# Two chunks at a time in a cross-attention: the order of transposes, value products and scores

## The chip, the core and the metric

The kernel runs on one core of one Trainium2 chip. Its time is the device time of one execution, in microseconds (us), given as the median of several runs. A profile of one execution shows what each engine did: TensorE (PE; its weight loads, which overlap it, are PEld), VectorE (DVE), ScalarE (ACT), GpSimd (POOL) and SyncE (SP), which issues transfers.

## The reference

Three residual blocks on x (2 batches, 256 tokens, 512 wide): a cross-attention on a context of 4096 tokens, a self-attention, and a mixture of experts. The change is in the first:

```python
q = (text_hidden @ Wq).reshape(B, T_text, 16, 128).transpose(0, 2, 1, 3)
k = (vision_tokens @ Wk).reshape(B, T_vis, 8, 128).transpose(0, 2, 1, 3)
v = (vision_tokens @ Wv).reshape(B, T_vis, 8, 128).transpose(0, 2, 1, 3)
k, v = jnp.repeat(k, 2, axis=1), jnp.repeat(v, 2, axis=1)
scores = jnp.einsum('bhtd,bhsd->bhts', q, k) / scale
scores = jnp.where(mask, scores, -jnp.inf)
attn = jax.nn.softmax(scores, axis=-1)
out = jnp.einsum('bhts,bhsd->bhtd', attn, v)
return out.transpose(0, 2, 1, 3).reshape(B, T_text, 2048) @ Wo
```

Each of the 8 key and value heads serves two query heads.

## The kernel before

The cross-attention works in 16 units: 2 batches with 8 key heads each. A unit's scores are 4 tiles (2 query heads, 2 token tiles of 128 rows) by 4096 context positions. The context is cut into 8 blocks of 512 columns (`SB`), and each block into 4 chunks of 128 (`NC`), so 32 chunks (`SCH`).

Every product is made from split operands: a high part (rounded to fp32r, by ScalarE) and a low part (what is left, by VectorE or GpSimd), with three matmuls (low by high, high by low, high by high). So the scores of one tile and block (`score`) are three 128x512 matmuls, and so is the value product of a chunk (`pv`); a block's keys (`keys_make`) and a chunk's values for four heads (`values_make`) are six.

For the value product the probabilities have to be turned. `turn(u, k)` transposes chunk k for the four tiles into one of three PSUM buffers (`tp`, `PT = 3`) with four transposes. ScalarE copies the buffer to its high part (`pt_high`, L688, tile `pth`), VectorE subtracts to get the low part (`pt_low`, L861, tile `ptl`), and `pv(u, k)` multiplies both with the values and adds up in the bank `ov`. `pv` runs two chunks behind `turn` (`LAG = 2`). A buffer's reuse is guarded at three places: `turn(u, k)` waits for the low part of chunk k-3 (L1086), `pt_high` waits for the value product of chunk k-3 (L687), and `pv` waits for its low part.

While unit u is turned and multiplied, unit u+1's scores are made beside it, so TensorE's order in a group (`group`, from L1119) is written out by hand: for each block n and each chunk t, a turn, a score of the block before (n-1), and a value product. Block n = 0 has no scores yet: there the first three key blocks and the query's low part are made. Behind blocks 1 to 5 comes one more key block. The scores and keys go through a ring of four PSUM banks (`ring`); VectorE reads a score out with the mask and the running maximum (`scores_out`, L871). ScalarE also takes the exponentials of unit u, piece by piece beside the chunks (`exp_ahead`).

Three places differ. Units 0 and 8 start a batch and have no projection of the unit before. Unit 7 has no scores beside it, since the next batch's values must come first: `first_part(1)` makes the value products of batch 1 for four heads (from chunk 12 on, `V_LAG`) beside its chunks. Unit 15 is the last and has neither.

The semaphores and the fixed order of each engine's instructions are all that sets the time; there is no scheduler.

Of the kernel before, what the change touches and what calls it, by code (L numbers as in the profile page):

```python
# [21 lines left out]
SCH = S // P  # L22
# [310 lines left out]
def cross(nc, ctx_in, mask, wk, wv, wo, q_dram, v_dram, attn_w, X, ident, prob, more, w_hi, w_lo, q_out, q_stored, ctx0, kh, kl, norm):  # L333
# [62 lines left out]
    with ExitStack() as ctx:  # L396
# [449 lines left out]
        def _(v):  # L846
# [92 lines left out]
            def first_part(b):  # L939
                u = b * HKV - 1  # L940
                R = first_base(b)
                for n in range(SB + V_LAG[b]):
# [4 lines left out]
                    for q in range(NC):  # L947
# [5 lines left out]
                        if b and n < SB:  # L953
                            pt_low(u, n * NC + q)
                        if n >= V_LAG[b]:
                            k = (n - V_LAG[b]) * NC + q
                            values_out(b, k, k)
                        if q == 1 and CTX_LAG[b] <= n < SB + CTX_LAG[b]:
                            context_low(b, n - CTX_LAG[b])
# [11 lines left out]
            def group(b, u, R, op, pv):  # L971
# [16 lines left out]
                for n in range(SB):  # L988
                    for t in range(NC):
                        if pv:  # L990
                            pt_low(u, n * NC + t)
                            if n == 0 and t == KEYS_BESIDE:
# [4 lines left out]
                        else:  # L997
# [39 lines left out]
        def _(pe):  # L1037
# [63 lines left out]
            def first_part(b):  # L1101
# [4 lines left out]
                for n in range(SB + V_LAG[b]):  # L1106
                    for q in range(NC):
                        k = n * NC + q
                        if b and n < SB:
                            turn(u, k)  # L1110
                        if n >= V_LAG[b]:
                            i = k - V_LAG[b] * NC
                            values_make(b, i, 0, i)
                        if b and LAG <= k < SCH + LAG:
                            pv(u, k - LAG)
# [3 lines left out]
            def group(b, u, R, op, pv_too):  # L1119
# [6 lines left out]
                if not pv_too:  # L1126
                    keys_make(R, 2, op)
                for n in range(SB):
                    for t in range(NC):
                        k = n * NC + t  # L1130
                        if pv_too:
                            turn(u, k)
                            if n == 0 and t == KEYS_BESIDE:
                                keys_make(R, 2, op)
                            if n == 1 and t == 0:
                                pe.wait_ge(s["q_lo"], q_count(b, u + 1))
                            if n >= 1:
                                score(R, n - 1, t, op)
                            if k >= LAG:
                                pv(u, k - LAG)  # L1140
                        else:
                            if k == 0:
                                pe.wait_ge(s["q_lo"], q_count(b, u + 1))
                            score(R, n, t, op)
                    if pv_too and 1 <= n <= SB - 3:
# [1103 lines left out]
```

## Time and profile before

| what | value |
|---|---|
| median of the runs | 1958.21 us (3 runs, 1956.75 to 1962.43) |
| span of the profiled execution, first to last instruction | 1954.8 us |
| busy, share of the span | TensorE 97%, VectorE 56%, ScalarE 50%, GpSimd 17% |
| mean granted clock of TensorE | 0.993 |
| 512 score low parts `ptl`, VectorE | 352.4 us, 689 ns each |
| 504 high parts `pth`, ScalarE | 301.5 us, 599 ns each |
| 2048 transposes, TensorE | 195.2 us and 195.8 us |

The profiled execution's own time was not measured apart from its span; the runs' median lies 3.4 us above it. A matmul's recorded duration is longer than its step, because matmuls are pipelined: the next one starts before the one ahead has ended. Steps are read from start to start. The granted clock is given as a share of 2.4 GHz; it has a second level at 1.2 GHz, which is 0.5.

### The profile page before, as it was taken

How to read it: one execution, taken by the hardware profiler on the slowest of the kernel's cores; microseconds unless marked ns; L12 is line 12 of the kernel's file. 1: busy time of each engine (PE TensorE's matmuls, PEld its weight loads, DVE VectorE, ACT ScalarE, POOL GpSimd, SP SyncE). 2: the span in 40 equal slices, each digit the busy share in tenths (PEclk: the TensorE clock that was granted, in tenths of full speed). 3: DMA queues.
4: the chain of work that ended last, by engine and by line, in shares of the span. 5: the costliest groups of instructions: out<-in, count | busy, mean ns of one | idle time of the engine just before them, and what ended most of it. 6: DMA issues, size and time to landing. Idle time of an engine off the chain costs nothing. (4 is left out here: it accounts for less than half of the span.)

```text
span 1954.8 us, 32112 instructions
## 1 busy us (share of the span) xinstructions
PE 1903.1 (97%) x10494; PEld 1595.7 (82%) x10494; DVE 1096.9 (56%) x2447; ACT 977.7 (50%) x2079; POOL 330.1 (17%) x241
## 2 busy tenths in 40 slices
PE   9999999999999989999999999999897999999998
PEld 6787888888888868878888888887765688999997
DVE  3567677677677665676677676676656530000003
ACT  3204676676676573055765775765745441121111
POOL 0300211211211113002112112112552300000001
PEclk9999999999999999999999999999999999999998
DMA  7651111111111146601111111111300907677552
GB/s 245 215 194 44 39 52 41 40 43 40 51 33 38 43 128 199 201 20 52 33 46 48 35 46 46 32 38 43 97 33 23 347 6 268 225 265 263 188 189 67
DMA packets 123281, 198.12 MB, mean 101 GB/s; under 512 B 12741, under 2 KB 62021, under 8 KB 119104
## 3 DMA queue, kind: packets, MB, share of 16 engines
q1 hardware_dynamic: 119040, 188.59, 29.0%
q10 hardware_dynamic: 2880, 4.55, 0.7%
q0 software_dynamic: 1280, 3.93, 0.6%
q8 instruction: 47, 0.77, 0.2%
q14 instruction: 34, 0.28, 0.0%
HBM read 151.50 MB, written 45.81 MB: 101 GB/s over the span
## 5 line engine op out<-in xcount | busy, mean ns | idle before, releaser
L861 DVE TENSOR_TENSOR crs_ptl<-crs_tp,crs_pth 128x512 fp32r<-128x512 f32 x512 | 352.4, 689 | 178.6 <-ACT crs_pth L688 177.9
L688 ACT ACTIVATE crs_pth<-crs_tp 128x512 fp32r<-128x512 f32 x504 | 301.5, 599 | 244.1 <-PE crs_tp L1088 240.8
L606 POOL TENSOR_TENSOR crs_vl<-crs_vraw,crs_vh 128x512 fp32r<-128x512 f32 x128 | 164.9, 1288 | 1070.9 <-ACT crs_vh L695 1070.8
L1079 PE MATMUL crs_ring<-crs_kh,crs_ql 128*128 128x512 f32 x512 | 234.2, 457 | 0.3 <-DVE crs_kl L865 0.3
L1098 PE MATMUL crs_ov<-crs_ptl,crs_vh 128*128 128x512 f32 x512 | 209.5, 409 | 9.2 <-DVE crs_ptl L861 7.0
L1079 PE MATMUL crs_ring<-crs_kh,crs_qh 128*128 128x512 f32 x512 | 202.3, 395 | 0.0
L1098 PE MATMUL crs_ov<-crs_pth,crs_vh 128*128 128x512 f32 x512 | 202.3, 395 | 0.0
L1079 PE MATMUL crs_ring<-crs_kl,crs_qh 128*128 128x512 f32 x512 | 201.4, 393 | 0.0
L1098 PE MATMUL crs_ov<-crs_pth,crs_vl 128*128 128x512 f32 x512 | 199.1, 389 | 0.0
L1088 PEld LDWEIGHTS crs_tp<-all_ident,crs_prob 128*128 128x128 f32 x1024 | 143.0, 140 | 68.7 <-ACT crs_more L677 4.2
L1088 PE MATMUL crs_tp<-all_ident,crs_prob 128*128 128x128 f32 x1024 | 195.2, 272 | 3.4 <-ACT crs_more L677 3.4
L677 ACT ACTIVATE crs_prob<-crs_prob,crs_nmax 128x512 f32<-128x512 f32 (+1 forms) x192 | 166.3, 867 | 63.2 <-DVE crs_nmax L876 63.2
L1088 PE MATMUL crs_tp<-all_ident,crs_more 128*128 128x128 f32 x1024 | 195.8, 273 | 0.0
L871 DVE CUSTOM_DVE_ANT_0 crs_more<-crs_ring,crs_maskb 128x512 f32<-128x512 f32 x256 | 172.6, 682 | 0.0
L871 DVE CUSTOM_DVE_ANT_0 crs_prob<-crs_ring,crs_maskb 128x512 f32<-128x512 f32 x256 | 172.4, 682 | 0.2 <-DVE attn_norm_ln_rstd L119 0.2
L677 ACT ACTIVATE crs_more<-crs_more,crs_nmax 128x512 f32<-128x512 f32 (+1 forms) x192 | 165.9, 864 | 0.0
L1894 DVE TENSOR_SCALAR ex_yT<-moe_bank,moe_b_cols 128x160 f32<-128x160 f32 x32 | 10.8, 378 | 272.6 <-PE moe_bank L2172 272.6
L865 DVE TENSOR_TENSOR crs_kl<-crs_ring,crs_kh 128x512 fp32r<-128x512 f32 x128 | 88.4, 691 | 132.1 <-ACT crs_kh L699 132.1
L1985 ACT ACTIVATE ex_hT<-moe_bank,moe_b_cols 128x160 f32<-128x160 f32 x128 | 43.4, 390 | 235.8 <-PE moe_bank L2148 235.8
L2148 PE MATMUL moe_bank<-moe_bufT,moe_w 128*128 128x160 f32 x1024 | 145.5, 302 | 0.7 <-ACT moe_bufT L1980 0.7
L2148 PEld LDWEIGHTS moe_bank<-moe_bufT,moe_w 128*128 128x128 f32 x1024 | 141.6, 192 | 2.8 <-issue 1.0
L1088 PEld LDWEIGHTS crs_tp<-all_ident,crs_more 128*128 128x128 f32 x1024 | 127.7, 141 | 0.0
(284 smaller groups left out, 3334.6 us busy)
## 6 DMA issues: line engine op xcount, KB each, us to landing
moe_w<-in_L_ffn_w SPq DMA_DIRECT2D x48, 1024.0 KB, 12.3
v_scratch<-crs_more SPq DMA_DIRECT2D x64, 512.0 KB, 2.9
crs_vraw<-v_scratch SPq DMA_DIRECT2D x128, 256.0 KB, 2.8
ex_w<-in_L_ffn_w SPq DMA_DIRECT2D x16, 1024.0 KB, 13.5
crs_prob<-in_ctx SPq DMA_DIRECT2D x16, 512.0 KB, 4.7
crs_wo<-in_L_xattn_Wo SPq DMA_DIRECT2D x16, 512.0 KB, 4.1
moe_w<-in_L_ffn_sw SPq DMA_DIRECT2D x8, 1024.0 KB, 13.7
qry_wq<-in_L_xattn_Wq SPq DMA_DIRECT2D x16, 256.0 KB, 4.0
```

Source lines behind the costliest of these rows:

```text
L606: nc.gpsimd.tensor_tensor(vl[:, n % VR, :, :], vraw[:, :, :], vh[:, n % VR, :, :].bitcast(F32), ALU.subtract).then_inc(s["v_lo"], 1)
L677: act.activation(w, w, ACT.Exp, bias=nmax[:, t:t + 1], accum_out=rs[:, t, PIECE_OF[n]:PIECE_OF[n] + 1]).then_inc(s["p_ready"], 1)
L688: act.activation(pth[:, k % PT, :], tp[k % PT][:, :], ACT.Copy).then_inc(s["pt_hi"], 1)
L861: v.tensor_tensor(ptl[:, k % PT, :], tp[k % PT][:, :], pth[:, k % PT, :].bitcast(F32), ALU.subtract).then_inc(s["pt_lo"], 1)
L865: v.tensor_tensor(kl[:, n % KR, :], ring[k_at(n, op) % RING][:, :], kh[:, n % KR, :].bitcast(F32), ALU.subtract).then_inc(s["ring_free"], 1)
L871: v.tensor_tensor_reduce(probs(t, n * BANK, (n + 1) * BANK), ring[at % RING][:, :], maskb[:, n * BANK:(n + 1) * BANK], op0=ALU.add, op1=AL ...
L1079: m = pe.matmul(ring[at % RING][:, :], a[:, t // RT, rows], w[:, n % KR, :], start=i == 0, stop=i == 2)
L1088: m = pe.transpose(tp[k % PT][:, t * P:(t + 1) * P], probs(t, k * P, (k + 1) * P), ident[:, :])
L1098: m = pe.matmul(ov[:, :], a[:, k // NC % VR, k % NC, :], w[:, k % PT, :], start=k == 0 and i == 0, stop=k == SCH - 1 and i == 2)
L1894: m = v.tensor_scalar(yT[:, c, :], y_ps[c // 2][:, c % 2 * SL:(c % 2 + 1) * SL], b_cols[:, bass.ds(e * KC + c, 1)], None, ALU.add)
L1985: m = act.activation(hT[:, 2 * n + q, :], h_ps[n % 2][:, q * SL:(q + 1) * SL], ACT.Gelu, bias=b1_cols[:, bass.ds(e * FC + (2 * n + q), 1)])
L2148: m = pe.matmul(h_ps[n % 2][:, q * SL:(q + 1) * SL], w1[i][:, c, fc * P:(fc + 1) * P], bufT[:, i, c, :], start=c == 0, stop=c == KC - 1)
```

## The change

Wherever TensorE went turn, score, value product for one chunk, it now takes two chunks: two turns, then two value products, then two scores (or two products for the values of batch 1). VectorE's order follows: two low parts, then two scores read out. The computation and the number of instructions stay as they are. ScalarE's, GpSimd's and SyncE's order is not touched.

```diff
@@ VectorE, group
-                        if pv:
+                        if pv and t % 2 == 0:
                             pt_low(u, n * NC + t)
-                            if n == 0 and t == KEYS_BESIDE:
+                            pt_low(u, n * NC + t + 1)
+                            if n == 0 and t == 0:
                                 query_low(b, u + 1)
                                 keys_low(b, R, u + 1, 2, op)
                             if n >= 1:
                                 scores_out(R, n - 1, t, op)
-                        else:
+                                scores_out(R, n - 1, t + 1, op)
+                        elif not pv:
@@ TensorE, first_part
+                for k in range(0, SCH + V_LAG[b] * NC, 2):
+                    if b and k < SCH:
+                        turn(u, k)
+                        turn(u, k + 1)
+                    if b and LAG <= k < SCH + LAG:
+                        pv(u, k - LAG)
+                        pv(u, k + 1 - LAG)
+                    if k >= V_LAG[b] * NC:
+                        i = k - V_LAG[b] * NC
+                        values_make(b, i, 0, i)
+                        values_make(b, i + 1, 0, i + 1)
@@ TensorE, group
                 for n in range(SB):
-                    for t in range(NC):
+                    for t in range(0, NC, 2):
                         k = n * NC + t
+                        turn(u, k)
+                        turn(u, k + 1)
+                        if k == 0:
+                            keys_make(R, 2, op)
+                        if n == 1 and t == 0:
+                            pe.wait_ge(s["q_lo"], q_count(b, u + 1))
+                        if k >= LAG:
+                            pv(u, k - LAG)
+                            pv(u, k + 1 - LAG)
+                        if n >= 1:
+                            score(R, n - 1, t, op)
+                            score(R, n - 1, t + 1, op)
@@ TensorE, the last unit
-            for k in range(SCH + LAG):
+            for k in range(0, SCH + LAG, 2):
                 if k < SCH:
                     turn(u, k)
+                    turn(u, k + 1)
                 if k >= LAG:
                     pv(u, k - LAG)
+                    pv(u, k + 1 - LAG)
```

VectorE's `first_part` changes in the same way. The order as it is built shows what stands in a row. First TensorE at chunks 4 and 5 of unit 0, where block 1 starts (`crs_tp` are the transposes' buffers, `crs_ring` the scores' banks, `crs_ov` the value product), before:

```order
L1088 MATMUL crs_tp1<-all_ident,crs_prob 128x128 x2
L1088 MATMUL crs_tp1<-all_ident,crs_more 128x128 x2
L1079 MATMUL crs_ring3<-crs_kh,crs_ql 128x512
L1079 MATMUL crs_ring3<-crs_kl,crs_qh 128x512
L1079 MATMUL crs_ring3<-crs_kh,crs_qh 128x512
L1098 MATMUL crs_ov<-crs_ptl,crs_vh 128x512
L1098 MATMUL crs_ov<-crs_pth,crs_vl 128x512
L1098 MATMUL crs_ov<-crs_pth,crs_vh 128x512
L1088 MATMUL crs_tp2<-all_ident,crs_prob 128x128 x2
L1088 MATMUL crs_tp2<-all_ident,crs_more 128x128 x2
```

and now:

```order
L1092 MATMUL crs_tp1<-all_ident,crs_prob 128x128 x2
L1092 MATMUL crs_tp1<-all_ident,crs_more 128x128 x2
L1092 MATMUL crs_tp2<-all_ident,crs_prob 128x128 x2
L1092 MATMUL crs_tp2<-all_ident,crs_more 128x128 x2
L1102 MATMUL crs_ov<-crs_ptl,crs_vh 128x512
L1102 MATMUL crs_ov<-crs_pth,crs_vl 128x512
L1102 MATMUL crs_ov<-crs_pth,crs_vh 128x512
```

Chunk 5's transposes into `crs_tp2`, which chunk 2 held, moved ahead of the score and of chunk 2's value product.

VectorE at the same place, from the query's low part on (`crs_ql`; `crs_kl` is a key's low part, the ISA rows are scores read out), before:

```order
L901 TENSOR_TENSOR crs_ql<-crs_qf,crs_qh 128x512
L865 TENSOR_TENSOR crs_kl<-crs_ring2,crs_kh 128x512
L861 TENSOR_TENSOR crs_ptl<-crs_tp2,crs_pth 128x512
L861 TENSOR_TENSOR crs_ptl<-crs_tp0,crs_pth 128x512
L861 TENSOR_TENSOR crs_ptl<-crs_tp1,crs_pth 128x512
L871 ISA crs_prob,crs_mx<-crs_ring3,crs_maskb 128x512
L871 ISA crs_mx 128x1
L861 TENSOR_TENSOR crs_ptl<-crs_tp2,crs_pth 128x512
```

and now:

```order
L901 TENSOR_TENSOR crs_ql<-crs_qf,crs_qh 128x512
L865 TENSOR_TENSOR crs_kl<-crs_ring2,crs_kh 128x512
L861 TENSOR_TENSOR crs_ptl<-crs_tp2,crs_pth 128x512
L861 TENSOR_TENSOR crs_ptl<-crs_tp0,crs_pth 128x512
L861 TENSOR_TENSOR crs_ptl<-crs_tp1,crs_pth 128x512
L861 TENSOR_TENSOR crs_ptl<-crs_tp2,crs_pth 128x512
L871 ISA crs_prob,crs_mx<-crs_ring3,crs_maskb 128x512
```

The low part of chunk 5 moved ahead of the first score; what stands ahead of chunk 2's low part (the third row) stayed.

TensorE in unit 7 at chunks 12 and 13, where the value products of batch 1 start (L1060, L1064 after the change), before:

```order
L1088 MATMUL crs_tp0<-all_ident,crs_prob 128x128 x2
L1088 MATMUL crs_tp0<-all_ident,crs_more 128x128 x2
L1060 MATMUL crs_ring0<-crs_kh,all_w_lo 128x512 x2
L1060 MATMUL crs_ring0<-crs_kl,all_w_hi 128x512 x2
L1060 MATMUL crs_ring0<-crs_kh,all_w_hi 128x512 x2
L1098 MATMUL crs_ov<-crs_ptl,crs_vh 128x512
L1098 MATMUL crs_ov<-crs_pth,crs_vl 128x512
L1098 MATMUL crs_ov<-crs_pth,crs_vh 128x512
L1088 MATMUL crs_tp1<-all_ident,crs_prob 128x128 x2
```

and now:

```order
L1092 MATMUL crs_tp0<-all_ident,crs_prob 128x128 x2
L1092 MATMUL crs_tp0<-all_ident,crs_more 128x128 x2
L1092 MATMUL crs_tp1<-all_ident,crs_prob 128x128 x2
L1092 MATMUL crs_tp1<-all_ident,crs_more 128x128 x2
L1102 MATMUL crs_ov<-crs_ptl,crs_vh 128x512
L1102 MATMUL crs_ov<-crs_pth,crs_vl 128x512
L1102 MATMUL crs_ov<-crs_pth,crs_vh 128x512
```

The value products of batch 1 moved behind chunk 13's transposes and two value products of unit 7.

## Rows read from the trace of the kernel before

**Rows 1.** The page's busy times, and one stretch of the loop by engines.

```profile
PE 1903.1 (97%) x10494; PEld 1595.7 (82%) x10494; DVE 1096.9 (56%) x2447; ACT 977.7 (50%) x2079; POOL 330.1 (17%) x241
...
core 0: us, PE busy (x) PEld busy (x) DVE busy (x) ACT busy (x) POOL busy (x), PEclk, DMA share, GB/s
...
450.00:500.00 50.00, 50.00 (x264) 41.38 (x263) 35.99 (x81) 35.22 (x75) 8.45 (x7) 1.00 0.15 45
```

**Rows 2.** Timeline (start, us, engine, line): the first transposes of two neighbouring loop chunks.

```profile
599.97 0.38 PE L1088 MATMUL crs_tp<-all_ident,crs_prob 128*128 128x128 f32 x2
...
601.80 0.38 PE L1088 MATMUL crs_tp<-all_ident,crs_prob 128*128 128x128 f32 x2
```

**Rows 3.** Timeline, TensorE, start of unit 6: chunks 0 and 1, keys, chunk 2.

```profile
620.51 0.38 PE L1088 MATMUL crs_tp<-all_ident,crs_prob 128*128 128x128 f32 x2
...
621.16 0.38 PE L1088 MATMUL crs_tp<-all_ident,crs_more 128*128 128x128 f32 x2
621.30 0.71 PE L1068 MATMUL crs_ring<-all_w_hi,crs_wl 128*128 128x512 f32 x2
...
622.77 0.38 PE L1088 MATMUL crs_tp<-all_ident,crs_prob 128*128 128x128 f32 x2
...
623.90 0.38 PE L1088 MATMUL crs_tp<-all_ident,crs_prob 128*128 128x128 f32 x2
```

**Rows 4.** Timeline, TensorE: twelve score matmuls alone; a chunk with keys behind it.

```profile
156.49 0.39 PE L1079 MATMUL crs_ring<-crs_kh,crs_ql 128*128 128x512 f32 x1
...
159.21 0.39 PE L1068 MATMUL crs_ring<-all_w_hi,crs_wl 128*128 128x512 f32 x1
...
196.90 0.38 PE L1088 MATMUL crs_tp<-all_ident,crs_prob 128*128 128x128 f32 x2
...
200.11 0.38 PE L1088 MATMUL crs_tp<-all_ident,crs_prob 128*128 128x128 f32 x2
```

**Rows 5.** Timeline: chunks 4 and 5 of unit 6, then of unit 14.

```profile
624.79 0.68 DVE L865 TENSOR_TENSOR crs_kl<-crs_ring,crs_kh 128x512 fp32r<-128x512 f32 x1
...
625.03 0.38 PE L1088 MATMUL crs_tp<-all_ident,crs_prob 128*128 128x128 f32 x2
...
625.39 0.68 DVE L861 TENSOR_TENSOR crs_ptl<-crs_tp,crs_pth 128x512 fp32r<-128x512 f32 x1
...
626.17 0.46 PE L1098 MATMUL crs_ov<-crs_ptl,crs_vh 128*128 128x512 f32 x1
...
626.92 0.38 PE L1088 MATMUL crs_tp<-all_ident,crs_prob 128*128 128x128 f32 x2
...
1303.18 0.38 PE L1088 MATMUL crs_tp<-all_ident,crs_prob 128*128 128x128 f32 x2
...
1303.54 0.68 DVE L861 TENSOR_TENSOR crs_ptl<-crs_tp,crs_pth 128x512 fp32r<-128x512 f32 x1
```

**Rows 6.** Timeline, unit 7: the first value products of batch 1 beside chunks 12 and 13.

```profile
710.77 0.71 PE L1060 MATMUL crs_ring<-crs_kh,all_w_lo 128*128 128x512 f32 x2
...
711.43 1.47 DVE L861 TENSOR_TENSOR crs_ptl<-crs_tp,crs_pth 128x512 fp32r<-128x512 f32 x2
...
712.23 0.43 PE L1098 MATMUL crs_ov<-crs_ptl,crs_vh 128*128 128x512 f32 x1
...
712.97 0.38 PE L1088 MATMUL crs_tp<-all_ident,crs_prob 128*128 128x128 f32 x2
...
715.50 0.38 PE L1088 MATMUL crs_tp<-all_ident,crs_prob 128*128 128x128 f32 x2
```

**Rows 7.** Groups of instructions: a score's first and last matmul (busy us, mean ns).

```profile
L1079 PE MATMUL crs_ring<-crs_kh,crs_ql 128*128 128x512 f32 x512 | 234.2, 457 | 0.3 <-DVE crs_kl L865 0.3
...
L1079 PE MATMUL crs_ring<-crs_kh,crs_qh 128*128 128x512 f32 x512 | 202.3, 395 | 0.0
```

**Rows 8.** The stretch in which the granted clock fell, and its timeline in unit 8.

```profile
850.00:900.00 50.00, 47.96 (x241) 39.15 (x240) 34.27 (x84) 38.14 (x78) 9.48 (x7) 0.97 0.12 35
...
864.19 1.10 PE L1068 MATMUL crs_ring<-all_w_hi,crs_wl 128*128 128x512 f32 x2
...
866.80 0.63 PE L1088 MATMUL crs_tp<-all_ident,crs_prob 128*128 128x128 f32 x2
```

More of the change, by code:

```diff
@@ L952, in first_part @@
                                 values_weight_low(b, 1)
-                        if b and n < SB:
+                        if b and n < SB and q % 2 == 0:
                             pt_low(u, n * NC + q)
-                        if n >= V_LAG[b]:
+                            pt_low(u, n * NC + q + 1)
+                        if n >= V_LAG[b] and q % 2 == 0:
                             k = (n - V_LAG[b]) * NC + q
                             values_out(b, k, k)
+                            values_out(b, k + 1, k + 1)
                         if q == 1 and CTX_LAG[b] <= n < SB + CTX_LAG[b]:
@@ L1105, in first_part @@
                         project(first_base(b), t, t, u - 1)
[L1106 to L1115, printed above, removed]
+                for k in range(0, SCH + V_LAG[b] * NC, 2):
[9 more added lines that the diff above has]
+                        values_make(b, i + 1, 0, i + 1)
                 for k in range(SCH):
@@ L1127, in group @@
                     keys_make(R, 2, op)
+                    pe.wait_ge(s["q_lo"], q_count(b, u + 1))
+                    for n in range(SB):
+                        for t in range(NC):
+                            score(R, n, t, op)
+                        if n <= SB - 4:
+                            keys_make(R, n + 3, op)
+                    return
                 for n in range(SB):
-                    for t in range(NC):
+                    for t in range(0, NC, 2):
                         k = n * NC + t
[L1131 to L1144, printed above, removed]
@@ L1145, in group @@
-                    if pv_too and 1 <= n <= SB - 3:
-                        keys_make(R, n + 2, op)
-                    if not pv_too and n <= SB - 4:
-                        keys_make(R, n + 3, op)
-                if pv_too:
-                    for t in range(NC):
-                        score(R, SB - 1, t, op)
-                    for k in range(SCH - LAG, SCH):
-                        pv(u, k)
+                        turn(u, k)
+                        turn(u, k + 1)
+                        if k == 0:
+                            keys_make(R, 2, op)
@@ new lines, in group @@
+                        if n == 1 and t == 0:
+                            pe.wait_ge(s["q_lo"], q_count(b, u + 1))
+                        if k >= LAG:
[4 more added lines that the diff above has]
+                            score(R, n - 1, t + 1, op)
+                    if 1 <= n <= SB - 3:
+                        keys_make(R, n + 2, op)
+                for t in range(NC):
+                    score(R, SB - 1, t, op)
@@ L1155, in _ @@
+                for k in range(SCH - LAG, SCH):
+                    pv(u, k)
             for b in range(B):
```

## Prediction

> **What bounds the kernel now.** I read the page first, then busy time by stretches, then the timeline of one unit. TensorE is busy 97% of the span [rows 1]. The change touches the cross-attention alone, which runs from about 185 to 1416 us. Inside its loops the stretch shown has TensorE busy for the whole 50.00 us, at the full clock, with VectorE at 35.99 and ScalarE at 35.22 [rows 1]. So the limit there is TensorE's own order: time is won only where its steps come closer together, and every new wait of TensorE is lost for good, because nothing later in the loop has slack to give back.
>
> Two steps of TensorE make the sum. A transpose costs 0.108 us from start to start (six in the 0.65 us from 620.51 to 621.16) [rows 3]. A 128x512 matmul in a long run of its kind costs 0.227 us (twelve in the 2.72 us from 156.49 to 159.21) [rows 4]. A loop chunk, four transposes (4T) and six matmuls (6M), would be 4 x 0.108 + 6 x 0.227 = 1.79 us, and takes 1.83 [rows 2]. The excess of 0.04 us is all that a better order of the same steps can reach.
>
> **What the pairs give back.** Where does that excess sit? Four shapes of the old order tell:
> - 4T + 3M (622.77 to 623.90) takes 1.13 us against 1.11 plain: 0.02 over [rows 3];
> - 4T + 6M takes 1.83 against 1.79: 0.04 over [rows 2];
> - 4T + 12M (196.90 to 200.11, the chunk that a key product follows) takes 3.21 against 3.15: 0.06 over [rows 4];
> - 8T + 6M (620.51 to 622.77, two chunks turned in a row at a unit's start) takes 2.26 against 2.23: 0.03 over [rows 3].
>
> The last is the new form, already in the old trace: twice the transposes do not cost more than four do. The excess grows with the matmuls behind them and flattens out. A pair of chunks was 2 x 0.04 = 0.075 over (unrounded 0.037 each) and becomes 8T + 12M, about 0.057 over as 4T + 12M is: 0.017 us less. A pair with a key product behind it was 0.037 + 0.057 and becomes about 0.057: 0.037 less. One unit has 9 pairs of the first kind and 5 of the second from chunk 4 on: 9 x 0.017 + 5 x 0.037 = 0.34 us. Fourteen units have scores beside them (units 0 to 6 and 8 to 14): **-4.7 us**. In the stretch where unit 7 shares TensorE with the value products of batch 1, a chunk is 4T + 9M, 2.53 us (712.97 to 715.50) against 2.47 plain; ten pairs save about 0.06 each: **-0.6 us**. Bounds of both together: 0, if the excess goes with the count of matmuls whatever the order, and about -11, if 8T + 12M had only the 0.03 of the 8T + 6M row (9 x 0.045 + 5 x 0.065 = 0.73 a unit, times 14, and 0.9). I stay near the lower end, since the 4T + 12M row has the same number of matmuls in a row as the new form.
>
> **What the pairs make TensorE wait for.** There are three buffers for the transposed chunks. The transposes of chunk k+1 write the buffer of chunk k-2, and so wait until VectorE has made the low part of k-2 (ptl). Before, chunk k's transposes were followed by a score, then by the value product of k-2, and only then by those of k+1. Now k+1 follows k at once: the same ptl is asked for one score (0.7 us) earlier. In the steady loop ptl(k-2) is done more than a pair earlier, and this costs nothing. At a unit's start it is not. There ScalarE has the exponentials, the high parts of the query and of a key ahead of the high part of chunk 2, and VectorE has the query's and the key's low parts (the key's at 624.79) ahead of ptl(2), which starts at 625.39 and takes 0.68, to 626.07 [rows 5]. None of this waits for the steps that are moved, so it stays where it is. Chunk 4's transposes start at 625.03. In the old order the value product of chunk 2 came at 626.17, where the score had brought TensorE anyway: from chunk 4 to chunk 5 (626.92) it took 1.89 against 1.83, so 0.06 was lost. In the new order chunk 5's transposes are due at 625.03 + 0.43 = 625.46 and can start at 626.17 at the earliest, if I give the signal the 0.10 that this row shows: a wait of 0.71, **0.65 more than before**. Unit 14 has the same picture (chunk 4 at 1303.18, ptl(2) from 1303.54) [rows 5]: 1303.54 + 0.68 + 0.10 - 1303.18 - 0.43 = 0.71. Fourteen units: 14 x 0.65 = **+9.1 us**. Bounds: 0.61 without any signal time (+7.7 in all), 0.71 with the old 0.06 not recovered (+9.9).
>
> Behind the waiting transposes are queued the value products of chunks 2 and 3 and two scores; who waits for these is ScalarE (buffer of chunk 5) and VectorE (the scores). I carried the row times on to chunk 13: the next asked-for parts are ready by 0.5 us or more, so it stays one wait per unit. VectorE's order also becomes two low parts, then two scores. The second low part needs ScalarE's second high part, so the scores of a pair are read later, but the ring of four banks covers two scores, and VectorE's 14 us of idle time in 50 [rows 1] cover its queue. The same steps are issued, no DMA moves, and SP and POOL keep their order.
>
> **The stretch of unit 7.** For its first twelve chunks ScalarE sets the pace, and pairs change nothing. At chunks 12 and 13 they do: ptl(10) and ptl(11) run from 711.43, so ptl(10) is done at about 712.12. Before, TensorE did a value product of batch 1 (710.77 to 712.23) in that time [rows 6]. Now chunk 13's transposes come first and wait: they start at 712.2, then 4T 0.43, six matmuls 1.40, and the two value products, twelve matmuls, 2.74 us: 716.8. The old order had the same work done at 715.50. **+1.3 us**, bounds 0 and +1.5 (the whole old 710.77 to 712.23). In the last unit no scores or value products stand between the chunks, and a low part is followed by the same four transposes and three matmuls in either order: 0.
>
> **Sum.** +9.1 + 1.3 - 4.7 - 0.6 = +5.1 us. The profiled span of 1954.8 us becomes 1959.9. The median of the runs is 1958.21, 3.4 above that span for what lies around it, so the forecast is 1958.2 + 5.1 = **1963.3 us**, 0.26% slower, which is just inside the 0.3% (5.9 us) that a measurement of this kernel can tell from no change.
>
> **Rivals.**
> - *The pace does not come back.* The old 3M, 6M and 12M rows give 0.007, 0.006 and 0.005 us of excess per matmul; if it goes with the count, pairs save nothing and the waits stand alone: 1958.2 + 10.4 = 1968.6, slower by 0.5%. It decides the sign of the verdict as soon as less than 4.5 of the 5.3 us come. For it: the excess per matmul is nearly flat. Against it: 4T + 12M has less excess per matmul than 4T + 6M. Chance 0.22.
> - *A cost for changing from transposes to matmuls.* The first matmul behind the transposes is recorded at 457 ns against 395 for its like [rows 7]. If those 62 ns were lost at each change, about 240 pairs would save one each, 15 us: 1963.3 + 5.3 - 15 = 1954, or 1946 if the wait were hidden too. Against it: 8T + 6M costs no less than the plain steps, and that first matmul starts early by as much as it is long. Chance 0.07.
> - *No wait at chunk 5* (VectorE's low part comes earlier than I carry over): 1958.2 + 1.3 - 5.3 = 1954. Chance 0.08.
> - *The clock.* In the one stretch of cross-attention where the granted clock fell (0.97 of 50 us), six matmuls took 2.61 us (864.19 to 866.80) against 1.47 at a normal unit start (621.30 to 622.77), 1.1 us lost [rows 3, 8]. If the longer runs of transposes with a wait inside brought that on in each of 14 units: +16, 1979. The stretch of rows 1 is at 1.00 with the same number of transposes, so I give it 0.03. The Trainium skill, "TensorE: Matmul & The Clock Gate", section on the PE-mode transpose, says that transposes do not count as TensorE activity in the way matmuls do, which would speak against longer runs of them; the trace of the loop, at 1.00 with 32 x 4 of them a unit, shows no harm from it.
>
> **How the numbers follow.** Forecast 0.60. With some 2.5 us of spread about +5.1 it gives slower by over 0.3% in four of ten and no measurable change in six. With the pace rival (slower), the clock (slower), the change cost (faster), and the missing wait (no change for the most part): faster 0.10, within 0.3% 0.45, slower 0.45. The range takes the missing wait's and the pace rival's times and a little for the runs: 1955 to 1969.5.
>
> **What would show it.** In the new profile each unit's chunk 5 has its transposes about 0.7 us behind chunk 4's last, released by VectorE's ptl (L861's line); two loop chunks take 3.64 us instead of 3.67; no wait at the other chunks of a loop unit; the transposes of chunk 13 in unit 7 wait over 1 us. I am wrong if a pair takes under 3.6, if scores wait for the ring, or if chunk 5 starts without a wait.

## The result, and the profile after

| | before | changed |
|---|---|---|
| median of the runs | 1957.72 us (19 runs) | 1964.3 us (19 runs) |
| span of the profiled execution | 1954.8 us | 1962.4 us |
| ratio of the runs | | 1.0031, 95% interval 1.0022 to 1.0040 |

The changed kernel is slower by 6.1 us by the ratio (0.0031 x 1957.7); the forecast was 5.1. The page of the changed kernel first: the span, the busy times and three groups (busy us, mean ns of one, idle time ahead of it with what ended most of it). TensorE's lines lie four further down than before: the transposes are L1092, a score L1083, a value product L1102, a projection L1051.

```profile
span 1962.4 us, 32114 instructions
...
PE 1900.4 (97%) x10494; PEld 1601.9 (82%) x10494; DVE 1124.2 (57%) x2447; ACT 979.3 (50%) x2079; POOL 329.8 (17%) x241
...
L861 DVE TENSOR_TENSOR crs_ptl<-crs_tp,crs_pth 128x512 fp32r<-128x512 f32 x512 | 351.0, 689 | 162.4 <-ACT crs_pth L688 160.9
...
L1102 PE MATMUL crs_ov<-crs_ptl,crs_vh 128*128 128x512 f32 x512 | 223.0, 436 | 1.7 <-DVE crs_ptl L861 1.7
...
L1092 PE MATMUL crs_tp<-all_ident,crs_prob 128*128 128x128 f32 x1024 | 197.0, 274 | 19.8 <-DVE crs_ptl L861 16.4
```

The busy shares are nearly as before (VectorE 57% for 56%) [rows 1], so they don't tell where the time went. The last line does: TensorE's transposes now have 19.8 us of idle time ahead of them, and VectorE's `ptl` ended 16.4 of it. The same two groups in the kernel before:

```profile
L1098 PE MATMUL crs_ov<-crs_ptl,crs_vh 128*128 128x512 f32 x512 | 209.5, 409 | 9.2 <-DVE crs_ptl L861 7.0
...
L1088 PE MATMUL crs_tp<-all_ident,crs_prob 128*128 128x128 f32 x1024 | 195.2, 272 | 3.4 <-ACT crs_more L677 3.4
```

So the idle time is not the loss: 9.2 us of waiting stood before ahead of the value products, where 1.7 is left, and a wait can be made good later. The loss is read from the starts of the transposes, since each chunk's first transpose is a milestone that both kernels have. The table holds the difference (changed less before) between such milestones, added up over the units:

| stretch | forecast | profiled executions |
|---|---|---|
| chunk 4 to chunk 6, 14 units | +9.1 | +9.0 (0.61 to 0.66 each) |
| chunk 6 to chunk 30, 14 units | -4.7 (with the pair at 4) | -4.1 |
| chunk 30 to the next unit's chunk 0, 14 units | 0 | +1.9 (twelve of 0.11 to 0.25, two of -0.04 and -0.05) |
| unit 7 | +0.7 | +1.6 |
| last unit | 0 | -0.8 |
| sum | +5.1 | +7.6 (the spans: +7.6) |

The first row's term for unit 8 has its chunks 0 to 4 in it, which ran in part at the lower clock before [rows 8] and not now. What follows the last value product took 542.7 us in both executions, and 540.1 to 546.6 in the profiles of the experiments below: that it cancels here is luck, and single spans would not have told the change's size.

**The wait at chunk 5** in unit 6, the same place as in [rows 5] (start, duration, engine, instruction; the idle time ahead of it in brackets):

```profile
628.34 0.38 PE L1092 MATMUL crs_tp<-all_ident,crs_prob 128*128 128x128 f32 x2
...
628.72 0.68 DVE L861 TENSOR_TENSOR crs_ptl<-crs_tp,crs_pth 128x512 fp32r<-128x512 f32 x1
...
629.45 0.44 PE L1092 MATMUL crs_tp<-all_ident,crs_prob 128*128 128x128 f32 x2 [0.51 <-DVE crs_ptl L861]
...
629.87 0.48 PE L1102 MATMUL crs_ov<-crs_ptl,crs_vh 128*128 128x512 f32 x1
```

Chunk 4's first transpose starts at 628.34, so chunk 5's is due at 628.77, and it starts at 629.45, right behind the end of `ptl(2)` at 629.40: 0.68 us late. The bracket says 0.51, because it counts idle time from the recorded end of the transpose ahead, which is later than its step.

**The head of the next unit**, which the forecast did not have. VectorE at the end of unit 2 in the changed kernel, from the first of the last six scores to the maximum; behind it the weight load of TensorE's fourth projection at the head of unit 3:

```profile
395.27 0.69 DVE L871 CUSTOM_DVE_ANT_0 crs_more<-crs_ring,crs_maskb 128x512 f32<-128x512 f32 x1 [0.15 <-PE crs_ring L1083]
...
396.57 0.18 DVE L880 TENSOR_REDUCE crs_rinv<-crs_rs 128x4 f32<-128x24 f32 x1
...
399.81 0.19 DVE L876 TENSOR_REDUCE crs_nmax<-crs_mx 128x4 f32<-128x32 f32 x1
...
404.57 0.19 PEld L1051 LDWEIGHTS crs_ring<-crs_woh,crs_ptl 128*128 128x128 f32 x1 [0.30 <-DVE crs_kl L865]
```

The same of the kernel before, and the first transposes of chunk 30, before and now:

```profile
390.46 0.38 PE L1088 MATMUL crs_tp<-all_ident,crs_prob 128*128 128x128 f32 x2
...
391.97 0.38 PE L1092 MATMUL crs_tp<-all_ident,crs_prob 128*128 128x128 f32 x2
...
392.33 0.68 DVE L871 CUSTOM_DVE_ANT_0 crs_more<-crs_ring,crs_maskb 128x512 f32<-128x512 f32 x1
...
398.01 0.19 DVE L876 TENSOR_REDUCE crs_nmax<-crs_mx 128x4 f32<-128x32 f32 x1
```

Six scores now stand in a row, with the sum's inverse (L880) among their reads. VectorE begins them 3.30 us behind chunk 30, not 1.87, and reads on without a wait until the maximum, which starts 7.84 us behind chunk 30 against 7.55 (8.03 and 7.74 to its end, as some expectations below count). ScalarE's exponentials and key parts of the next unit start from that maximum, and TensorE meets the delay at the projections, which wait for the low part of a key to free a bank of the ring (0.30 us of idle time of the weight load in the last row of the first block).

**Unit 7.** TensorE and VectorE around chunks 12 and 13 (713.13 is chunk 12's first transpose, 715.54 chunk 13's):

```profile
713.13 0.38 PE L1092 MATMUL crs_tp<-all_ident,crs_prob 128*128 128x128 f32 x2
...
714.80 1.47 DVE L861 TENSOR_TENSOR crs_ptl<-crs_tp,crs_pth 128x512 fp32r<-128x512 f32 x2
...
715.54 0.69 PE L1092 MATMUL crs_tp<-all_ident,crs_prob 128*128 128x128 f32 x2 [1.82 <-DVE crs_ptl L861]
```

Chunk 13 waits 1.82 us, as forecast (over 1). Two stretches of the same execution (us, busy us of each engine with its instructions, granted clock, DMA share, GB/s):

```profile
690.00:720.00 30.00, 22.71 (x116) 17.29 (x115) 17.84 (x27) 28.41 (x59) 3.83 (x3) 0.94 0.28 91
...
715.50:718.00 2.50, 2.46 (x8) 2.17 (x9) 0.98 (x2) 2.18 (x5) 0.73 (x1) 0.50 0.00 0
```

This was not forecast: behind that wait TensorE ran 2.5 us at 0.50, its lower level, in this execution.

### The profile page after: what moved, and what is told of

It is laid out like the page before. It is cut to its first block and busy times, and to the rows that moved or that the text cites. A ratio compares the mean times of both kernels' runs of the same rounds, so it can differ in the third digit from the quotient of the medians.

```text
span 1962.4 us, 32114 instructions
## 1 busy us (share of the span) xinstructions
PE 1900.4 (97%) x10494; PEld 1601.9 (82%) x10494; DVE 1124.2 (57%) x2447; ACT 979.3 (50%) x2079; POOL 329.8 (17%) x241
## 5 line engine op out<-in xcount | busy, mean ns | idle before, releaser
L1102 PE MATMUL crs_ov<-crs_ptl,crs_vh 128*128 128x512 f32 x512 | 223.0, 436 | 1.7 <-DVE crs_ptl L861 1.7
L1092 PE MATMUL crs_tp<-all_ident,crs_prob 128*128 128x128 f32 x1024 | 197.0, 274 | 19.8 <-DVE crs_ptl L861 16.4
L1102 PE MATMUL crs_ov<-crs_pth,crs_vh 128*128 128x512 f32 x512 | 202.0, 395 | 0.0
L1083 PE MATMUL crs_ring<-crs_kh,crs_ql 128*128 128x512 f32 x512 | 201.4, 393 | 0.3 <-DVE crs_kl L865 0.3
L1083 PE MATMUL crs_ring<-crs_kh,crs_qh 128*128 128x512 f32 x512 | 201.1, 393 | 0.0
L1102 PE MATMUL crs_ov<-crs_pth,crs_vl 128*128 128x512 f32 x512 | 199.7, 390 | 0.0
L1083 PE MATMUL crs_ring<-crs_kl,crs_qh 128*128 128x512 f32 x512 | 199.2, 389 | 0.0
L1092 PE MATMUL crs_tp<-all_ident,crs_more 128*128 128x128 f32 x1024 | 195.7, 273 | 0.0
L1092 PEld LDWEIGHTS crs_tp<-all_ident,crs_prob 128*128 128x128 f32 x1024 | 133.9, 141 | 60.6 <-DVE crs_ptl L861 22.7
L699 ACT ACTIVATE crs_kh<-crs_ring 128x512 fp32r<-128x512 f32 x128 | 76.1, 595 | 127.7 <-PE crs_ring L1072 127.7
```

Of the source, the lines that this page charges most:

```text
L699: act.activation(kh[:, n % KR, :], ring[k_at(n, op) % RING][:, :], ACT.Copy).then_inc(s["keys_hi"], 1)
L1083: m = pe.matmul(ring[at % RING][:, :], a[:, t // RT, rows], w[:, n % KR, :], start=i == 0, stop=i == 2)
L1092: m = pe.transpose(tp[k % PT][:, t * P:(t + 1) * P], probs(t, k * P, (k + 1) * P), ident[:, :])
L1102: m = pe.matmul(ov[:, :], a[:, k // NC % VR, k % NC, :], w[:, k % PT, :], start=k == 0 and i == 0, stop=k == SCH - 1 and i == 2)
```

## Experiments

All times are medians; a ratio is to the kernel before in runs on the same chip, with its 95% interval. In the traces each kernel is compared by the same milestones.

### The old order at chunks 4 and 5 alone

```diff
 turn(u, k)
+if k == 4:
+    pe.wait_ge(s["q_lo"], q_count(b, u + 1))
+    score(R, 0, 0, op); pv(u, 2)
+    turn(u, 5)
+    score(R, 0, 1, op); pv(u, 3)
+    continue
 turn(u, k + 1)
...
+if pv and n == 1 and t < 2:          # VectorE
+    pt_low(u, n * NC + t)
+    scores_out(R, 0, t, op)
```

> The changed kernel, with chunks 4 and 5 alone put back in the old order (turn 4, score, value product of 2, turn 5, score, value product of 3) in the 14 units with scores beside them; every other pair stays. Theory (one wait of 0.65 us a unit, because chunk 5's transposes are asked for before VectorE's ptl(2) is done): the stretch from chunk 4 to chunk 6 goes back from 4.37 to 3.73 us, 14 x 0.64 = 9.0 us less than the changed kernel: about 1955.3, some 2.5 under the kernel before, since the gain of the other pairs stays. Rival 1 (the wait is only passed on: the next pair meets the late ptl(3) instead): chunks 6 and 7 wait in its place and the time stays at 1962 to 1964. Rival 2 (the loss lies in the pace of the pairs): not more than 14 x 0.02 back, 1964.

Measured: 1952.5 us, ratio 0.9967 (0.9956 to 0.9979): faster than the kernel before by 6.5 us and than the changed kernel by 11.8. Chunks 4, 5 and 6 of unit 2:

```profile
335.49 0.38 PE L1095 MATMUL crs_tp<-all_ident,crs_prob 128*128 128x128 f32 x2
...
337.41 0.38 PE L1095 MATMUL crs_tp<-all_ident,crs_prob 128*128 128x128 f32 x2
...
339.24 0.38 PE L1095 MATMUL crs_tp<-all_ident,crs_prob 128*128 128x128 f32 x2
```

From chunk 4 to 6 it is 3.75 us (4.36 in the changed kernel), and nothing of that comes back at chunk 6: both rivals fall as they were put. But the gain is larger than the wait. From chunk 6 to 30 thirteen of the fourteen units take another 0.4 us less than in the changed kernel (unit 12 had that already there), 5.1 us in all. The pairs run at another pace, so a part of the loss did lie there, more than the second rival allowed.

### The pair at chunks 4 and 5 alone

The reverse: the kernel before with one pair in each unit.

```diff
+if pv_too and k in (4, 5):
+    if k == 4:
+        turn(u, 4); turn(u, 5)
+        pe.wait_ge(s["q_lo"], q_count(b, u + 1))
+        pv(u, 2); pv(u, 3)
+        score(R, 0, 0, op); score(R, 0, 1, op)
```

> The kernel before, with the pair order at chunks 4 and 5 of the 14 scored units and nowhere else. Theory (the wait at chunk 5 alone is dearer than the whole change, and the other pairs give some of it back): 1957.7 + 14 x 0.65 = 1966.8, slower than the changed kernel by some 2.5. Rival 1 (the old order behind it takes the wait up, since its parts are ready earlier then): 1958 to 1962. Rival 2 (the wait is brought about by the pairs ahead of it, at chunks 0 to 3, which hold VectorE's parts up): no wait at chunk 5 and 1958.

Measured: 1967.8 us, ratio 1.0051 (1.0038 to 1.0065), +9.7 us. One pair at the wrong place costs more than the whole change. Unit 2:

```profile
337.89 0.38 PE L1094 MATMUL crs_tp<-all_ident,crs_prob 128*128 128x128 f32 x2
...
338.99 0.44 PE L1094 MATMUL crs_tp<-all_ident,crs_prob 128*128 128x128 f32 x2 [0.50 <-DVE crs_ptl L861]
```

Chunk 5 is at 1.10 behind chunk 4, with 0.43 of transposes, as in the changed kernel. Every scored unit loses 0.61 to 0.65 between chunks 4 and 6, and gains nothing later. (Unit 8 loses 1.20 there and is 0.62 shorter ahead of it, where the kernel before ran at the lower clock.) So the wait needs none of the other pairs.

### The key's parts later, all pairs kept

The wait is taken from its other side. ScalarE's and VectorE's parts of the unit's third key block stand ahead of chunk 2's parts; here they go behind chunk 3's.

```diff
 if n == 0 and t == 0:                 # VectorE
     query_low(b, u + 1)
-    keys_low(b, R, u + 1, 2, op)
+if n == 0 and t == 2:
+    keys_low(b, R, u + 1, 2, op)
...
 if n == 0 and q == KEYS_BESIDE:       # ScalarE
     query_high(u + 1, R)
-    keys_high(R, 2, op)
+if n == 0 and q == 3:
+    keys_high(R, 2, op)
```

> The changed kernel with every pair kept, but with the high part (ScalarE) and the low part (VectorE) of the unit's third key block moved from behind chunk 1 to behind chunk 3, so that chunk 2's high and low parts come some 0.5 us earlier. Theory (chunk 5's transposes wait for ptl(2), and ptl(2) is late because of what VectorE and ScalarE have queued ahead of it): the wait falls from 0.65 to about 0.15 us, 14 x 0.5 = 7.0 us less: 1957.3 at the pair's pace of 3.647 us; if the wait also sets which of two paces the pairs run at (3.647 in most units of the changed kernel, 3.613 in all units of the run with the old order at chunks 4 and 5), the pairs run at 3.613 and it is 14 x 0.4 less again: 1951.7. Rival (ptl(2) is late because of its own transposes or of the value products, not of the queue): the wait and the time stay, 1964.

Measured: 1953.3 us, ratio 0.9963 (0.9948 to 0.9977). Chunks 4 and 5 of unit 2:

```profile
335.00 0.38 PE L1094 MATMUL crs_tp<-all_ident,crs_prob 128*128 128x128 f32 x2
...
335.52 0.44 PE L1094 MATMUL crs_tp<-all_ident,crs_prob 128*128 128x128 f32 x2
```

Chunk 5 is at 0.52, 0.09 behind its due time: the wait is gone with all the pairs in place, because `ptl(2)` comes earlier. That settles its cause: VectorE's and ScalarE's queues ahead of `ptl(2)`, not the pairs as such. Again the pairs run at the quicker pace, in 12 of 14 units.

### The end of a unit: scores first, and the old order

Two edits of the last pair (chunks 30 and 31) of the changed kernel. The first puts its two scores ahead of its two value products, on TensorE alone:

```diff
+if k == SCH - 2:
+    score(R, n - 1, t, op); score(R, n - 1, t + 1, op)
 if k >= LAG:
     pv(u, k - LAG); pv(u, k + 1 - LAG)
-if n >= 1:
+if n >= 1 and k < SCH - 2:
     score(R, n - 1, t, op); score(R, n - 1, t + 1, op)
```

> The changed kernel, with the two scores ahead of the two value products at the last pair (chunks 30 and 31) of each scored unit, so that six scores no longer stand in a row there. Theory (with six in a row VectorE reads the last scores later, nmax comes 0.29 us later after chunk 30's turn than before, and the head of the next unit waits at its projections for 0.18 us): nmax back by about 0.3, the stretch from chunk 30 to the next unit's chunk 0 back from 13.41 to about 13.22 us, in all some 1.9 us less: 1962.4. Rival (the head of a unit is late for another reason, such as the phase in which the wait at chunk 5 leaves ScalarE): the stretch stays at 13.4, time unchanged at 1964.3.

Measured: 1978.2 us, ratio 1.0105 (1.0090 to 1.0120), 14 us worse than the changed kernel instead of 2 better. Unit 2, ScalarE and VectorE:

```profile
396.83 0.60 ACT L688 ACTIVATE crs_pth<-crs_tp 128x512 fp32r<-128x512 f32 x1 [1.96 <-PE crs_ov L1102]
...
397.46 0.69 DVE L861 TENSOR_TENSOR crs_ptl<-crs_tp,crs_pth 128x512 fp32r<-128x512 f32 x1 [1.86 <-ACT crs_pth L688]
...
402.52 0.19 DVE L876 TENSOR_REDUCE crs_nmax<-crs_mx 128x4 f32<-128x32 f32 x1
```

The high part of chunk 31 writes the buffer that the value product of chunk 28 reads. With that product behind two scores, ScalarE waits 1.96 us for it, VectorE 1.86 us for ScalarE, and the scores that are long made are queued on VectorE behind that low part. The maximum comes over 1 us later (8.88 us behind chunk 30, which starts at 393.64), and twelve units lose 1.0 each against the changed kernel. The edit was a bad one for its purpose, but it shows how stiff this chain is: moving only TensorE's steps makes VectorE's order wrong.

The second puts both engines back to the old order there:

```diff
+if k == SCH - 2:                      # TensorE
+    for i in range(2):
+        turn(u, k + i); score(R, n - 1, t + i, op); pv(u, k + i - LAG)
+    continue
...
+if pv and n == SB - 1 and t >= 2:     # VectorE
+    pt_low(u, n * NC + t); scores_out(R, n - 1, t, op)
```

> The changed kernel with the old order of TensorE and of VectorE at chunks 30 and 31 alone (turn, score, value product, twice). The run with two scores ahead of two value products there lost 1.03 us a unit, since ptl(31) waits for the value product of chunk 28 by way of ScalarE's high part, and the last scores are queued on VectorE behind ptl(31). Theory (the unit's head is late by 0.15 us because the last scores are read late): the stretch from chunk 30 to the next unit's chunk 0 goes back from 13.41 to 13.22 us, nmax from 8.03 to 7.74 us behind chunk 30's first transpose: 1964.3 - 1.9 = 1962.4. Rival (the head is late because of the wait at chunk 5): the stretch stays at 13.41, 1964.3.

Measured: 1961.7 us, ratio 1.0011 (1.0002 to 1.0019). The maximum of unit 2, with chunk 30 at 392.10:

```profile
399.65 0.18 DVE L876 TENSOR_REDUCE crs_nmax<-crs_mx 128x4 f32<-128x32 f32 x1
```

That is 7.55 us behind chunk 30, as before. The stretch to the next unit is 13.22 us again (13.41 in the changed kernel), and the fourteen stretches together give back 2.0 us. The wait at chunk 5 is still there in this kernel, so the rival falls: the head of a unit is late because the scores are read late. That is read from the stretches; the time by itself would not show it, since eight units of this profile also ran at the quicker pace, 2.8 us less from chunk 6 to 30 than in the changed kernel.

### Unit 7 in the old order

The edit puts the loop of `first_part` back on TensorE and VectorE; the diff is that of the change, reversed, for this function.

> The changed kernel, with the old order in the stretch that unit 7 shares with the value products of batch 1 (TensorE and VectorE); pairs elsewhere. Theory (chunk 13's transposes wait 1.8 us because the value products of batch 1 no longer fill that time, and the clock drops behind the wait): unit 7 gives back the 1.6 us that it lost: 1962.7. Rival (the stretch at the lower clock is not brought on by the wait but only lies elsewhere: it was at the start of unit 8 before): unit 7 gains 1.6, unit 8 loses 0.6 again: 1963.3.

Measured: 1964.4 us, ratio 1.0036 (1.0022 to 1.0050); no difference from the changed kernel can be read from the times. The trace gives unit 7 back its old length (171.4 us from its chunk 0 to that of unit 8, 173.2 in the changed kernel), with the lower clock at the head of unit 8 instead (0.91 from 860 to 880 us), where it cost nothing on balance: of unit 8, chunks 0 to 2 took 1.6 us more than in the changed kernel and chunks 2 to 6 took 1.6 less. How much of unit 7's 1.6 us was the clock is told by the second profile of the changed kernel below.

### Transposes in pairs, scores and value products in turn

Which part of a pair sets its pace? This is the first experiment's kernel, where two chunks are still turned in a row, with the matmuls in the old alternation behind them.

```diff
-if k >= LAG:
-    pv(u, k - LAG); pv(u, k + 1 - LAG)
-if n >= 1:
-    score(R, n - 1, t, op); score(R, n - 1, t + 1, op)
+for i in range(2):
+    if n >= 1:
+        score(R, n - 1, t + i, op)
+    if k >= LAG:
+        pv(u, k + i - LAG)
```

> The run with the old order at chunks 4 and 5 (1952.5), with the transposes of two chunks still in a row, but score and value product in turn behind them (score, value product, score, value product). Theory (what the pairs give back hangs on how often TensorE goes from transposes to matmuls, whatever these matmuls are): the same pace of 3.613 us a pair and 1952.5. Rival (part of the gain comes from leaving out the changes between scores and value products): a pair of about 3.64 us and 1957 to 1958.

Measured: 1956.5 us, ratio 0.9986 (0.9977 to 0.9996). The pace is the same to 0.01 us a pair (3.61 in 13 of 14 units), as the theory said; the time is not, for a reason that neither theory had. The maximum of unit 2, with chunk 30 at 389.67:

```profile
397.87 0.19 DVE L876 TENSOR_REDUCE crs_nmax<-crs_mx 128x4 f32<-128x32 f32 x1
```

It is 8.20 us behind chunk 30 (7.84 in the changed kernel): the value product of chunk 28 stands behind a score, as in the scores-first run, and twelve heads lose 0.36 to 0.41 each against the first experiment's kernel. So the gain in pace comes from the transposes in a row, and the value products ahead of the scores are there for the buffers, not for the pace.

### The three mends together

The old order at chunks 4 and 5, at 30 and 31, and in unit 7; pairs everywhere else.

> The changed kernel with the old order at three places: chunks 4 and 5, chunks 30 and 31 (TensorE and VectorE), and the whole of unit 7's stretch; pairs at all other chunks. Theory (the three losses are separate and add up): 1952.5 of the run with chunks 4 and 5 alone, less 13 x 0.15 = 1.9 at the heads of the units and less 1.8 in unit 7: 1948.8, 0.45% under the kernel before. Rival (the old order at the end of a unit throws the pairs of the next unit into the slower pace of 3.647): 14 x 0.42 dearer, 1954.7.

Measured: 1948.5 us, ratio 0.9949 (0.9935 to 0.9964): faster than the kernel before by 10 us and than the changed kernel by 16. All 14 scored units run at 3.61 us a pair, so the rival falls. The page of this kernel:

```profile
span 1945.3 us, 32112 instructions
...
PE 1891.8 (97%) x10494; PEld 1601.6 (82%) x10494; DVE 1116.7 (57%) x2447; ACT 978.2 (50%) x2079; POOL 330.3 (17%) x241
...
L1093 PE MATMUL crs_tp<-all_ident,crs_prob 128*128 128x128 f32 x1024 | 196.1, 273 | 7.0 <-DVE crs_ptl L861 3.7
```

The transposes have 7.0 us of idle time ahead of them where the changed kernel had 19.8.

### A wait in the middle of a unit, and a second profile of the changed kernel

The pairs had two paces. In the changed kernel's own trace both can be seen: chunk 20 of unit 11 and its next pair, then the same of unit 12.

```profile
1128.55 0.38 PE L1092 MATMUL crs_tp<-all_ident,crs_prob 128*128 128x128 f32 x2
...
1130.81 0.40 PE L1083 MATMUL crs_ring<-crs_kh,crs_ql 128*128 128x512 f32 x1
1131.05 0.39 PE L1083 MATMUL crs_ring<-crs_kl,crs_qh 128*128 128x512 f32 x1
...
1132.20 0.27 PE L1092 MATMUL crs_tp<-all_ident,crs_prob 128*128 128x128 f32 x1
...
1201.17 0.38 PE L1092 MATMUL crs_tp<-all_ident,crs_prob 128*128 128x128 f32 x2
...
1203.42 0.39 PE L1083 MATMUL crs_ring<-crs_kh,crs_ql 128*128 128x512 f32 x1
1203.64 0.39 PE L1083 MATMUL crs_ring<-crs_kl,crs_qh 128*128 128x512 f32 x1
...
1204.78 0.38 PE L1092 MATMUL crs_tp<-all_ident,crs_prob 128*128 128x128 f32 x2
```

3.65 and 3.61 us for the same instructions. The slower one has matmul steps that jump between 0.224 and 0.236 to the end of the pair, the quicker one has steps of 0.226 to 0.227 from the fourth step to the last but one. To find what switches between them, a wait was put into the kernel with three mends:

```diff
+if k == 20:
+    pe.wait_ge(s["pt_lo"], u * SCH + 21)
 turn(u, k + 1)
```

> The run with three mends (1948.5), with one wait added in the middle of a unit: the transposes of chunk 21 also wait until VectorE has ptl(20), some 1.7 us later than they are due, in the 14 scored units: about 14 x 1.7 = 24 us more, 1972. The question is the pace of the pairs on either side of it, 3.613 or 3.647 us. Theory (the pace is set anew at each wait of TensorE in front of transposes and then stays): 3.613 at chunks 6 to 20 of all units, as in the run without the wait, and 3.647 in part of the units from chunk 22 on. Rival (the pace is set once at the start of a unit, by what stands at chunks 0 to 5): 3.613 on both sides in all units.

> The changed kernel once more, for a second look at what differed between the profiled executions of kernels that share its wait: the pace of the pairs behind chunk 5 (3.647 us in 13 of its 14 units, 3.613 in one), and the stretch at the lower clock behind chunk 13's wait in unit 7. Theory (both are chance from one execution to the next): another split of the 14 units between 3.647 and 3.613, and unit 7's chunk 14 at 24.75 us behind chunk 0 without the lower clock, or 26.04 with it. Rival (both belong to this kernel): 13 of 14 at 3.647 again and 26.04.

Measured: 1975.9 us and 1966.0 us (one run each; the kernel before 1956.6). TensorE in unit 2 of the kernel with the wait; chunks 18, 21, 22, and the key products (L1073) that end the pairs at 18 and 22:

```profile
367.79 0.38 PE L1093 MATMUL crs_tp<-all_ident,crs_prob 128*128 128x128 f32 x2
...
371.40 0.62 PE L1073 MATMUL crs_ring<-all_w_hi,crs_wl 128*128 128x512 f32 x2
...
375.01 0.43 PE L1093 MATMUL crs_tp<-all_ident,crs_prob 128*128 128x128 f32 x2 [1.65 <-DVE crs_ptl L861]
...
378.26 0.38 PE L1093 MATMUL crs_tp<-all_ident,crs_prob 128*128 128x128 f32 x2
...
381.90 0.62 PE L1073 MATMUL crs_ring<-all_w_hi,crs_wl 128*128 128x512 f32 x2
```

The pair at 18 takes 3.61 us up to its key products (371.40 less 367.79), the pair at 22, behind the wait, 3.64. So it is in every unit: before the wait 13 of the 14 units run at 3.61 (unit 8, which began at the lower clock, at 3.65), behind it none does, to the unit's end. Chunk 21 starts 1.80 us after it is due (375.01 against 372.77 + 0.44), and the unit is 2.0 us longer from chunk 20 to 28 than without the added wait.

The second profile of the changed kernel had 3 of 14 units at 3.61 where the first had 1, and other units. Unit 7 of it, without the lower clock behind the same wait:

```profile
690.00:720.00 30.00, 22.70 (x123) 17.30 (x122) 18.01 (x27) 29.02 (x59) 3.87 (x3) 1.00 0.31 95
```

Its chunk 14 comes 24.75 us behind chunk 0, against 26.04 in the first profile and 23.74 before: three other kernels with this order in unit 7 (the key's parts later, the old order at 30 and 31, and the transposes in pairs) have 24.73 to 24.75. So 1.3 us of the changed kernel's loss at chunk 14 was the clock of that one execution. Over the whole unit it is 172.2 us against 171.6 before, +0.6.

The lower clock in unit 7 does not need the wait at chunk 13. Of the twelve profiles four show it there: three of the seven with pairs in unit 7, among them the first experiment's kernel and the one with scores first (chunk 14 at 26.46 and 26.41), and one of the five with the old order. That one is the kernel with three mends; a value product ahead of chunk 12, and a stretch:

```profile
705.20 0.80 PE L1103 MATMUL crs_ov<-crs_ptl,crs_vh 128*128 128x512 f32 x1 [1.60 <-DVE crs_ptl L861]
...
705.00:708.00 3.00, 2.80 (x9) 2.31 (x10) 2.18 (x4) 3.00 (x5) 0.00 (x0) 0.50 0.47 160
```

TensorE is at 0.50 ahead of chunk 12's transposes (706.64), behind a wait that the kernel before has in the same place, with the clock at 1.00 from 690 to 720 us:

```profile
709.61 0.50 PE L1098 MATMUL crs_ov<-crs_ptl,crs_vh 128*128 128x512 f32 x1 [1.61 <-DVE crs_ptl L861]
```

Unit 7 took 172.9 us in the kernel with three mends, against 171.4 to 171.7 in the other four.

## Why the prediction was right, and where it was not

**The wait at chunk 5** was right in place, cause and size: forecast 0.65 a unit, measured 0.61 to 0.66. The two chunk-5 runs and the run with the key's parts later show it as the cause, not only as a neighbour of the loss.

**The pace** came back about as forecast in the changed kernel: 0.26 in each of the thirteen slower units from chunk 6 to 30, where the forecast's working gives 0.30 for those twelve pairs (7 x 0.017 + 5 x 0.037). At the slower pace the pairs with a key product gave 0.038 each, the others 0.008 and, for the last two of a unit, 0.020. The near match rests on a coincidence. The forecast took the pair's excess from the 4T + 12M row of the old trace, 0.057, and the slower pace has 0.060 (3.647 less the plain 3.587). The quicker pace has 0.026 (3.613 less 3.587), nearer to the 0.03 of the 8T + 6M row; the forecast named this end (0.73 a unit, 0.64 for the twelve pairs) and stayed away from it, for the reason that the matmuls in a row are as many as in the 4T + 12M row. The first experiment's kernel gets 0.65 a unit. The excess thus does not have to grow with the matmuls behind the transposes; which pace a unit gets is set behind its waits.

**The rival that the pace does not come back** falls: a pair is shorter at either pace (3.655 before, 3.647 and 3.613 now). **The rival of a cost for changing** from transposes to matmuls had 62 ns a pair and a chance of 0.07. At the quicker pace a pair saves 42 ns, or 72 with a key product, and the run with paired transposes alone ties the gain to the halved number of changes. So it was nearer than its chance says; in the changed kernel the waits hid it. **The clock** rival did not come: from 450 to 500 us the granted clock is 1.00 in the changed kernel, where TensorE is busy for 49.49 of 50 us, with 32 x 4 transposes a unit in rows of eight. The Trainium skill, "TensorE: Matmul & The Clock Gate", section on the PE-mode transpose, says that transposes do not count as busy time of TensorE in the way matmuls do; no harm from that shows in this trace.

**The step that failed** is the sentence that VectorE's idle time covers its queue when the scores of a pair are read later. This holds in the middle of a unit. At its end it does not: six reads and the inverse stand in a row without a gap, and the maximum behind them releases the next unit. Forecast 0, measured +1.9. An average of 14 us idle in 50 says nothing about the one place where a queue is on the path.

**Unit 7**: forecast +1.3 - 0.6 = +0.7, measured +0.6 without the lower clock. The wait's share was +1.0 at chunk 14, and the pairs behind it gave back 0.4: both terms were forecast about a third too large, and their sum came out right by luck. The further 1.0 of the profiled execution is the clock, which the second profile of the same kernel did not have. **The last unit** gained 0.8 where 0 was forecast (42.2 us to its last value product before, 41.4 now). In the seven profiles with pairs there and the full clock throughout, it took 41.4 to 42.5 us, and 42.5 with the old order in the second experiment's kernel. Most of that gain may belong to this one execution; no run tells.

**The sum** came out 1.0 to 1.5 us too low against the runs, and 2.5 against the profiled execution: the heads (1.9), the clock in unit 7 and the pace, less the last unit. With a ratio of 1.0031 the change lies at the 0.3% that the forecast took as the least that can be told from no change; the interval of the runs is clear of 1. Two figures of the forecast do not follow from its own terms: its range begins at 1955, above the 1954 of the missing wait that it is said to take in, and the 1946 of the changing rival with the wait hidden would be 1944.5 (1953.6 less 9.1).

## What to carry to other kernels

Before two producers' steps are put in a row, find for each buffer when its last reader is done and how much earlier the new order asks for it. Do that at the start and the end of the loop too, since one pair at the wrong place cost more here than all the others gave. Grouping is best used where its inputs are ready, with the old order kept at the few places where they are not: that turned a loss of 6 us into a gain of 10. When a reader's order follows a producer's, look at what the last read of the round releases, not at the reader's mean idle time.

## What was not expected of the hardware

The same twenty instructions of a pair, with every operand ready, ran at one of two paces, 3.613 or 3.647 us, and kept it from a wait to the end of the unit. With a wait of some 0.65 us at chunk 5, 23 of 70 units (five profiles) ran at the quicker one; with none or with 0.1 us, 53 of 56 (four profiles); behind the added wait, with 1.80 us, none of 14. The wait is not all of it: of the five profiles with the wait, the three that have the pair at a unit's end show the quicker pace in 6 of 42 units, the two with another order there (scores first, old order) in 17 of 28. Why the end of a unit should bear on this is not shown. That a wait of TensorE ahead of transposes can cost more than its own length is shown by the added wait (2.0 us from chunk 20 to 28, for 1.80). What inside TensorE holds the pace is open: in the pairs compared, ScalarE's and VectorE's instructions ahead of the scores start at the same distance behind the pair's start to within 3 ns in both.

A matmul step at the quicker pace is 0.226 to 0.227 us for 512 columns. The Trainium skill, "TensorE: Matmul & The Clock Gate", section "Wait — 56ns, not 53.3ns?", gives 0.2157 us for back-to-back matmuls of that width; the measured step is the one that fits this kernel.

The lower clock (0.50) came behind the 1.82 us wait of unit 7 in one execution of the changed kernel and not in the other, with the same wait; over all profiles it came in that unit in four of twelve, with either order. What decides it is open.
